# Four graph attention layers on eight cores: the first column tile of the first weights gets a transfer of its own

**Profile.** One profiled execution on the slowest core, in us unless ns is written; L12 is line 12 of the kernel. 1 busy time (PEld: TensorE's weight loads), 2 busy tenths in 40 slices (PEclk: granted clock), 3 DMA queues, 4 the chain that ended last, 5 costly groups with the idle time before them and its releaser, 6 DMA issues. The chain is left out here.

```text
span 515.4 us, 14558 instructions; the slowest of 8 cores (506.5 to 515.4 us)
## 1 busy us (share of the span) xinstructions
PE 487.1 (95%) x6138; PEld 385.9 (75%) x6138; DVE 396.4 (77%) x759; ACT 366.1 (71%) x706; POOL 27.4 (5%) x37
## 2 busy tenths in 40 slices
PE   5999999998999999999999999899999998999890
PEld 2676567554898896686699867666999897899790
DVE  0759807767474876997845678698999999999996
ACT  1335834676956966598942769897999989788774
POOL 1000000000001010000001000002001000100002
PEclk9999999999899999999999999999999999999897
DMA  8963000016101205002001013401403220110003
GB/s 209 282 124 84 2 0 1 0 12 153 43 3 43 82 4 146 20 3 84 1 3 44 0 42 107 97 8 41 126 3 106 64 84 3 42 47 4 3 3 124
DMA packets 19989, 28.91 MB, mean 56 GB/s; under 512 B 5786, under 2 KB 9499, under 8 KB 19924
## 3 DMA queue, kind: packets, MB, share of 16 engines
q1 hardware_dynamic: 18336, 23.12, 16.4%
q0 software_dynamic: 1008, 3.67, 2.5%
q10 hardware_dynamic: 580, 1.18, 0.9%
HBM read 25.76 MB, written 2.21 MB: 54 GB/s over the span
## 5 line engine op out<-in xcount | busy, mean ns | idle before, releaser
L1501 ACT ACTIVATE tm<-f_rows,steep 128x512 bf16<-128x512 f32 (+1 forms) x224 | 140.7, 713 | 19.5 <-DMA f_rows<-f_dram 15.3
L1784 PEld LDWEIGHTS banks<-regionB,tm 128*128 128x128 bf16 (+1 forms) x1536 | 53.2, 98 | 5.4 <-DVE tm L1223 2.5
L1784 PE MATMUL banks<-regionB,tm 128*128 128x66 bf16 (+1 forms) x1536 | 54.8, 195 | 2.1 <-DVE tm L1223 1.3
L1223 DVE TENSOR_TENSOR tm<-tm,priorT 128x2048 bf16<-128x2048 bf16 x32 | 38.9, 1220 | 21.0 <-ACT tm L1501 20.9
L1598 PE MATMUL banks<-wx,regionA 128*128 128x256 f32 (+2 forms) x224 | 51.2, 382 | 0.0
L1598 PEld LDWEIGHTS banks<-wx,regionA 128*128 128x128 f32 x224 | 41.6, 189 | 6.8 <-issue 1.0
L1598 PE MATMUL banks<-regionA 128*128 128x512 f32 x96 | 43.0, 597 | 0.0
L899 POOL TENSOR_TENSOR moments<-moments,minus_half 128x4 f32<-128x4 f32 (+1 forms) x17 | 20.8, 1225 | 295.0 <-DVE moments L1150 291.6
L1598 PEld LDWEIGHTS banks<-regionA 128*128 128x128 f32 x96 | 17.8, 190 | 19.3 <-issue 19.1
L1784 PEld LDWEIGHTS banks<-regionC,tm 128*128 128x128 fp8e4 x768 | 26.6, 97 | 1.9 <-issue 1.1
L1784 PE MATMUL banks<-regionC,tm 128*128 128x65 bf16 x768 | 27.5, 193 | 0.0
(11 more groups left out here) (267 smaller groups left out, 1004.6 us busy)
## 6 DMA issues: line engine op xcount, KB each, us to landing
f_rows<-f_dram SPq DMA_DIRECT2D x56, 256.0 KB, 4.2
xTA<-in_xT_dram POOLq DMA_DIRECT2D x3, 512.0 KB, 7.4
xB<-in_x_dram POOLq DMA_DIRECT2D x3, 512.0 KB, 4.1
wx<-in_L_gnn_W_fc_dram SPq DMA_DIRECT2D x2, 512.0 KB, 10.9
tm<-in_adj_dram SPq DMA_DIRECT2D x1, 1024.0 KB, 6.4
out_dram<-tC SPq DMA_DIRECT2D x2, 512.0 KB, 5.0
xTC<-in_xT_dram SPq DMA_DIRECT2D x2, 256.0 KB, 6.2
w<-in_L_gnn_mlp_w_dram ACTq DMA_DIRECT2D x2, 256.0 KB, 6.4
```

The source lines that it names most:

```text
L1223: dve.tensor_tensor(x, x, mask, ALU.min).then_inc(L[l].T_ready.sem, 1)
L1501: act.activation(out, f1[:, :], ACT.Relu, scale=-STEEP, bias=at(l, r).steep[:, t, h:h + 1]).then_inc(L[l].step_ready.sem, 1)
L1784: last = pe.matmul(out[:, at_t * n:(at_t + 1) * n], w[:, j, t * P:(t + 1) * P], x, start=(at_t == 0 and j == 0 and part == 0), stop=(t == ...
```

**Timings so far.**

| | before |
|---|---|
| median of 3 runs | 516.08 us (515.72 to 517.94) |
| the profiled execution | 517.25 us |
| span of its slowest core (core 7) in the trace | 515.4 us |
| spans of the 8 cores | 506.5 to 515.4 us |
| TensorE busy | 487.1 us, 95% of the span |
| VectorE busy | 396.4 us, 77% |
| ScalarE busy | 366.1 us, 71% |
| mean granted TensorE clock, cores | 0.984 to 0.992 |

**Reference program.**

```python
# x: 32 graphs x 512 nodes x 256; adj: 512 x 512; all float32
x = _layernorm(x + _L0_gnn_ref(x, adj, ...), axis=-1)      # layer 0, of which the change touches the first product
x = _layernorm(x + _L1_gnn_ref(x, adj, adj[None], ...), axis=-1)
x = _layernorm(x + _L2_gnn_ref(x, adj, ...), axis=-1)
x = _layernorm(x + _L3_gnn_ref(x, adj, ...), axis=-1)

def _L0_gnn_ref(x, adj, mlp1_w, mlp1_b, mlp2_w, mlp2_b, W_fc, a_fc, W_hand, a_hand):
    out = relu(x @ mlp1_w + mlp1_b)        # mlp1_w is 256 x 512
    residual = out
    out = _gat(relu(out), None, W_fc, a_fc)
    ...
```

**Patch.** The transfer of half 0 of `w1` (128 rows of 512 columns) becomes two: columns 0 to 127, and columns 128 to 511. The transfer of half 1 follows them as before. The first of the three counts on semaphore `w1_loaded[0]`. The other two count on `w1_loaded[1]`, so whoever waits for it waits for 32 instead of 16. On TensorE `mlp1.0.0` waits for the first semaphore, and every other `mlp1` step of graph 0 for the second.

```diff
@@ GpSimd, load_x
                     if r == 1:
-                        gp.wait_ge(w1_loaded[1], 16)
+                        gp.wait_ge(w1_loaded[1], 32)
@@ ScalarE, start
-            for k in range(KD):
-                act.dma_start(w1[:, k, :], mlp1_w[k * P:(k + 1) * P, :]).then_inc(w1_loaded[k], 16)
+            for k, n in ((0, slice(0, P)), (0, slice(P, HID)), (1, slice(0, HID))):
+                act.dma_start(w1[:, k, n], mlp1_w[k * P:(k + 1) * P, n]).then_inc(w1_loaded[int(k > 0 or n.start > 0)], 16)
@@ TensorE, mlp1
                         if r == 0:
-                            pe.wait_ge(w1_loaded[k], 16)
+                            late = int(k > 0 or c > 0)
+                            pe.wait_ge(w1_loaded[late], 32 if late else 16)
                             pe.wait_ge(x0_loaded[k], 16)
```

**Effect.** Change in run time: +0.61%.

With the change the kernel takes 520.61 us (median of 6 runs, 519.78 at the lowest), the kernel before, run beside it, 517.50 us. The ratio is 1.0061, with a 95% interval of 1.0032 to 1.0091. It is slower, by 3.1 us, against 1.7 predicted.

A forecast was written before the change was run, and what follows sets the result against it. TensorE, busy 95% of the span, was taken to bound the kernel after the start. A pause of 1.2 to 1.6 us, plus 0.86 at about half, less 0.2, gave +1.7: 516.1 to 517.8 us, range 516.1 to 519.4.

The forecast's parts named there:

- What bounds the kernel, and whether a delay at the start reaches the end: Whole kernel: TensorE waits for data at the start, then bounds it, busy 95%; time lost early reaches the end almost in full.
- The gain: First matmul, at 6.03 us before: half 0 of xT holds TensorE to about 5.8, so at most 0.2 us sooner.
- The pause: Second step (column tile 1 of half 0): TensorE waits for half 1 until 9.1 to 9.5, losing 1.2 to 1.6 us.
- The slow instructions after the pause: TensorE behind the pause: if it starts slow again, two more instructions run at 0.86 us, 0.86 us more, weighed about half.
- The sum: Whole kernel: pause plus half the slow restart, less the 0.2 gain, +1.7 us; 516.1 becomes 517.8 us, 0.3% slower.
- strongest way to end slower: Every core pauses and stays slow longest, half 1 lands a microsecond later behind smaller rows: 1.6 + 0.9 + 1.0, 519.6 us.

**Why the direction was right and the size too small.**

The main cause is the coarser wait. Every product of graph 0 but the very first waits for the rest of half 0 and for half 1 together, because the two count on one semaphore. TensorE therefore stood still after one product until half 1 had landed, at 9.7 us in the mean of the cores instead of going on at 7.5. With the three transfers kept and each product waiting only for what it reads, the kernel took 517.72 us, ratio 1.0002 (0.9973 to 1.0030), where the change gave 1.0061 and, run again, 1.0064.

- **What bounds the kernel, and whether a delay at the start reaches the end.** The prediction said nearly in full, since TensorE is busy 95% of the span and its order is fixed. Right: in the trace its work behind the first four products slipped by 2.9 us and the mean core span by 2.6 (3.4 over all runs of the repetition).
- **The gain: at most 0.2 us, since `xT` lands at about 5.8 whatever happens to `w1`.** The reason was wrong. Over the traces that have the divided transfers (four, eight cores each) half 0 of `xT` landed 3.4 us after its issue, over the two that have the undivided ones 4.5 us; the first product began at 4.6 us instead of 5.5. But the gain is worth nothing. With exact waits the second step began at 7.0 us instead of 7.5, because six cores had to wait for the rest of half 0, and the bias products at 11.5 us, as before (11.4), because more of the instructions between came at the slow distance. With the change all eight cores waited for half 1, whenever the first product had run.
- **The pause: 1.2 to 1.6 us.** The mechanism was right and the size too small: 2.2 us in the mean. This is the step that failed, and in it the landing of half 1. It was put no more than 0.4 us later, for one more issue ahead of it; it landed 1.3 us later in the mean (9.7 against 8.4), 0.45 by the issue and 0.85 because it took 8.0 us instead of 7.2 (7.8 against 6.9 over the four and the two traces). That the step was sized on one core did not make it small: before, half 1 landed 0.8 us behind the start of the second step on that core (8.7 and 7.87) and 0.9 us in the mean (8.4 and 7.5). GpSimd's restart at 9.04, taken for TensorE's, made it larger, as GpSimd goes on 0.26 us later than TensorE in the trace of the change.
- **The slow instructions after the pause: 0.86 us, counted at half.** Measured 0.7 us. With the first product made three times, so that TensorE had been busy for 4.2 to 5.5 us before it paused, the stretch behind the pause took 2.8 us instead of 4.6, the kernel 519.03 us instead of 521.01, and the mean core span was 512.6 us instead of 514.0.
- **Base and range.** The sum stood on 516.08 us, the median of three runs; over six runs the kernel before takes 517.50. Of the 2.8 us between 517.8 and 520.6, 1.4 are this shift of the base and 1.4 the terms above (pause 0.8, slow instructions 0.3, gain 0.2, with rounding). Either alone would have ended near 519.2, inside the range, which went to 519.4. The prediction's strongest way to end slower, 519.6 us, named most of what happened: a long pause, a slow restart, half 1 landing a microsecond later. That it does so behind smaller rows is not shown.
- **How the loss divides** rests on the mean core span over all runs: +2.5 us with the old transfers and the coarse wait alone, +0.8 with the new transfers and exact waits, +3.4 with both. The 2.5 is larger than its own traced execution showed (bias 0.9 us later), so this division is less sure than the cause.

The rate of TensorE. The profile's granted clock does not show the two speeds here: it reads 1.00 while core 5 of the changed kernel waits and restarts (window, its length, PE busy, instructions, granted clock, DMA share, GB/s).

```profile
5.00:10.00 5.00, 2.04 (x2) 1.00 0.97 244
10.00:15.00 5.00, 4.60 (x9) 1.00 0.61 212
```

The distances of the instructions do: 0.85 us and 0.43 us, a factor of two. The 1.00 says little here: in this trace the first record of the granted clock on core 5 starts at 13.40 us, at full speed, and the profile counts the time ahead of it, for which there is no record, as full too. At 13.40 us the distances change (loads at 12.27, 13.12 and 13.69); on the other cores too the instructions are 0.85 us apart ahead of their first record and about half that behind it. In the mean of the cores that record starts at 10.0 us in the kernel before, at 13.5 with the change and at 8.8 with the first product made three times. The Trainium skill, "TensorE: Matmul & The Clock Gate", section "Part 1: The HAM clock gate", names two clocks, 1.2 GHz for an engine that has been idle, which is the default, and 2.4 GHz for one that has been busy. The factor of two agrees. In the change TensorE had done one product and was still at the lower rate when it paused, and so it went on at it. With the repeats core 0 reached the higher rate at 6.98 us, ahead of its pause, and kept it over the 1.7 us; on core 5 the record starts at 9.76 us, inside the pause of 0.7 us, and the instructions behind it come 0.43 us apart.

**What to carry to other kernels.**

Cutting a transfer so that the first consumer starts sooner moves the wait to the second consumer: look up when that one wants its data, and when its piece lands. Pieces that different steps read need counts of their own; where semaphores are short, merge counts that one and the same step waits for, not ones of different steps. And size such a term on all cores and on enough runs: here the cores of the kernel before differed by 3.2 us in when the first product began, as much as the whole effect, and the median of three runs lay 1.4 us below that of six.

**What the runs showed of the hardware.**

**With `w1`'s first half divided, the transfers on the other queue land sooner and the next one on its own queue later.** Mean us from issue to landing, eight cores a trace:

| | half 0 of xT | half 1 of xT | half 1 of w1 | first half of W_fc |
|---|---|---|---|---|
| undivided (2 traces) | 4.5 | 6.4 | 6.9 | 9.1 |
| divided (4 traces) | 3.4 | 5.5 | 7.8 | 8.2 |

The three transfers on SyncE's queue landed 0.9 to 1.1 us sooner after their issue, and half 1 of `w1`, behind the divided half on ScalarE's queue, 0.9 us later, with its issue 0.45 us later on top. That queue moved its 1.18 MB in 580 packets before and in 724 after. The Trainium skill, "DMA: Bandwidth & Descriptors", section "Queues, rings and completion order", says that both issuing engines' queues run on the same 16 DMA engines, and that each of these takes whole packets from the queues in turn. The table agrees with that: smaller packets on one queue would give the other a larger share of the bytes. No run here varied the row size alone, so this is argued and not shown.

**Cores come in pairs of unequal length.** Within each of the pairs 0/1, 2/3, 4/5 and 6/7 the spans differ by 4.3 to 7.4 us in the trace of the kernel before and by 5.2 to 7.2 us in that of the changed one. The spans of the changed kernel:

```profile
core 0: 515.9 us, clock 0.990
core 1: 510.1 us, clock 0.991
core 2: 516.6 us, clock 0.989
core 3: 510.8 us, clock 0.987
core 4: 511.6 us, clock 0.990
core 5: 518.8 us, clock 0.987
core 6: 510.9 us, clock 0.992
core 7: 516.1 us, clock 0.990
```

In 30 runs of the kernel before, 118 of 120 pairs were more than 3 us apart. It is mostly the core whose bias products started later that ends later (21 of 24 pairs in six traces), even where they started under a microsecond apart. What makes a few tenths at the start into 5 us at the end was not tried and stays open.
